# ScalarE's copies of transposed queries and keys, moved between the two sets of exponentials

### What does this kernel compute?

```python
def _layer(x, wqkv, qs, ksc, wo, lg, lb, w1, b1, w2, b2):
    h = shift_token(x)
    q, k, v = jnp.split(h @ wqkv, 3, axis=-1)          # then to heads
    q, k = rotary_xpos(l2norm(q) * qs, l2norm(k) * ksc)
    # each window of 64 queries looks at its own and the window before
    sim = jnp.einsum('bhwid,bhwjd->bhwij', bq, bk)
    sim = jnp.where(mask, -jnp.finfo(sim.dtype).max, sim)
    attn = jax.nn.softmax(sim, axis=-1)
    out = jnp.einsum('bhwij,bhwjd->bhwid', attn, bv)
    x = x + o @ wo
    ...                                                # layer norm, gated feed-forward
    return x
```

### What was edited?

`copy_qk(k + 2)`, two copies of 128x512 from PSUM, stands behind `exponentials(k + 1, 0)` and ahead of `exponentials(k + 1, 1)` in ScalarE's program, where it stood behind both. Nothing else is changed.

```diff
                 if is_unit(k + 1):
                     exponentials(k + 1, 0)
-                    exponentials(k + 1, 1)
                 if is_unit(k + 2):
                     copy_qk(k + 2)
+                if is_unit(k + 1):
+                    exponentials(k + 1, 1)
                 if is_unit(k + 3):
                     squares(k + 3)
```

### What did one profiled run look like?

How to read it: one execution, slowest core, us unless ns; L and a number is a source line. 1 busy time by engine, 2 the same in 40 slices (tenths; PEclk the granted TensorE clock), 3 DMA queues, 4 the chain that set the end, 5 groups by cost and what they waited for, 6 DMA issues and landing times. The chain is left out here.

```text
span 1730.5 us, 30612 instructions
## 1 busy us (share of the span) xinstructions
PE 1320.2 (76%) x9787; PEld 889.0 (51%) x9851; DVE 1208.1 (70%) x3201; ACT 990.3 (57%) x2258; POOL 710.7 (41%) x782
## 2 busy tenths in 40 slices
PE   2377788567888889898889888886389999450984
PEld 1134444335566555566656566564256666340873
DVE  5788888457888777777667888874467777730663
ACT  4755555346776776777676677774344535530551
POOL 1367777633333343333323333331222323445465
PEclk9667776778999999999999999997689989755997
DMA  2000000201111101111110111110014101003210
GB/s 56 0 0 1 1 1 1 101 16 23 29 23 23 26 20 25 29 23 29 23 26 21 26 29 23 23 26 21 0 53 123 32 16 31 2 22 116 66 53 14
DMA packets 44495, 50.78 MB, mean 29 GB/s; under 512 B 21025, under 2 KB 32163, under 8 KB 44210
## 3 DMA queue, kind: packets, MB, share of 16 engines
q1 hardware_dynamic: 41554, 42.48, 9.5%
q0 software_dynamic: 2784, 6.35, 1.1%
HBM read 17.15 MB, written 11.97 MB: 17 GB/s over the span
## 5 line engine op out<-in xcount | busy, mean ns | idle before, releaser
L925 ACT ACTIVATE a_prob<-a_psS,a_nmax,a_rc 128x128 f32<-128x128 f32 x512 | 192.3, 456 | 154.0 <-DVE a_nmax L1114 153.0
L759 PE MATMUL a_psA<-s_wqkv,a_hT 128*128 128x512 f32 x384 | 189.8, 632 | 21.9 <-DVE a_o L1123 11.9
L1023 POOL TENSOR_TENSOR a_qr<-a_cq,a_sq_rot 128x512 f32<-128x512 f32 x64 | 81.5, 1273 | 298.2 <-DVE a_sq_rot L1089 298.2
L1112 DVE TENSOR_REDUCE a_mraw<-a_psS 128x4 f32<-128x512 f32 x128 | 87.7, 685 | 102.6 <-PE a_psS L778 102.3
L759 PEld LDWEIGHTS a_psA<-s_wqkv,a_hT 128*128 128x128 f32 x384 | 70.7, 197 | 101.6 <-issue 76.4
L399 POOL TENSOR_TENSOR s_root<-s_ss,con_sb 128x4 f32<-128x4 f32 x104 | 104.7, 1007 | 31.7 <-DVE s_ss L356 28.1
L854 PE MATMUL a_psT<-a_fnT,s_up 128*128 128x512 f32 x192 | 97.8, 633 | 22.5 <-issue 13.4
L1026 POOL TENSOR_TENSOR a_ck<-a_ck,a_sk_rot 128x512 f32<-128x512 f32 x64 | 81.6, 1275 | 75.5 <-DVE a_sk_rot L1089 75.5
L492 PE MATMUL s_psY<-s_hC,con_sb 128*128 128x320 f32 x208 | 110.7, 641 | 0.0
L1032 POOL TENSOR_TENSOR a_krn<-a_ck,a_rc 128x512 f32<-128x512 f32 x64 | 66.7, 1042 | 101.4 <-issue 94.0
L824 PE MATMUL a_psA<-a_v_skew,a_probT 128*64 128x65 f32 x1024 | 87.0, 229 | 27.0 <-ACT a_probT L932 26.4
(11 more groups left out here) (304 smaller groups left out, 3808.5 us busy)
## 6 DMA issues: line engine op xcount, KB each, us to landing
a_v_skew<-a_v SPq DMA_DIRECT2D x112, 130.0 KB, 2.4
by_expert<-s_pad SPq DMA_DIRECT2D x1, 5050.5 KB, 19.9
e_blk<-by_expert SPq DMA_DIRECT2D x39, 129.5 KB, 2.1
s_wts<-ew SPq DMA_DIRECT2D x8, 515.0 KB, 4.3
a_ft<-y_tok SPq DMA_DIRECT2D x16, 128.0 KB
a_ft<-y_tok SPq DMA_DIRECT2D x16, 127.0 KB
s_wqkv<-wqkv SPq DMA_DIRECT2D x1, 1536.0 KB, 9.0
s_Cs<-s_xc SPq DMA_DIRECT2D x8, 128.0 KB, 2.3
```

The lines of the kernel that those rows point to most:

```text
L759: pe.matmul(psA[:, i, :], h, w["wqkv"][:, layer(n), i, :], start=True, stop=True).then_inc(sem, 1)
L925: last = act.activation(prob[:, r, p, :], psS[:, r, p * P:(p + 1) * P], ACT.Exp, bias=nmax[:, r, p:p + 1], scale=rc[:, k % 4, h:h + 1])
L1023: pool.tensor_tensor(qr[:, :], cq[:, :], sq_rot[:, :], ALU.add).then_inc(S.qr, 1)
L1112: step(dve, dve.tensor_reduce(mraw[:, r, :], psS[:, r, :].rearrange("p (h c) -> p h c", h=PAIRS), AX.X, ALU.max, negate=True), S.mraw, 2 * ...
```

### How long did it take before?

| | |
|---|---|
| measured times | 1733.26, 1743.89, 1744.88 us (median 1743.89) |
| the profiled execution's own time | 1732.27 us |
| its span in the profile | 1730.5 us |
| busy over the span | PE 76%, DVE 70%, ACT 57%, POOL 41% |
| exponentials (L925, ACT, 512 of them) | 192.3 us busy, 154.0 us idle before them, 153.0 us of it until VectorE's maxima (L1114) |
| 800 to 846 us (four steps) | PE 42.37, DVE 36.06, ACT 31.23, POOL 15.94 us busy; PE clock 1.00 |

### What happened to the run time?

| | before | after |
|---|---|---|
| measured times | 1732.88, 1733.26, 1743.89, 1744.88 us | 1717.37, 1719.39, 1719.53, 1725.53 us |
| median | 1738.58 us | 1719.46 us |
| time of the profiled execution | 1732.27 us | 1725.53 us |
| exponentials (ACT) | 192.3 us busy, 153.0 us waiting for VectorE's maxima | 194.8 us busy, 146.0 us |
| copies of the probabilities, idle until TensorE's transposes | 27.0 us | 15.2 us |

The ratio is 0.99 with a 95% interval of 0.9862 to 0.9939: the kernel is 1% faster, 17 us, and the attention stage alone is 16.6 us shorter in the two traces. The two profiled executions differ by less than that, 6.7 us.

The account below looks back on a forecast made before the run. Attention steps of about 11 us were a ring through four engines, none full. TensorE gains of 0.15 and some 0.2 us plus ScalarE's gaps made 0.6 us a turn, at most 9.6 us, taken as 8: 1736 us, range 1722 to 1750.

Parts of the forecast that it names:

- the side: Whole kernel: faster, by 8 us or 0.45%; chances 0.12 faster by over 1%, 0.79 within 1%, 0.09 slower by over 1%.
- That inputs are ready and the copies fill the gap: ScalarE between the two exponential sets: key transposes end at 802.94, first exponentials about 803.78, so copies fill 0.17 us.
- That the gap is worth 0.12 to 0.17 us, in two steps of a turn: ScalarE ahead of the second exponentials: the two steps without a TensorE gain each give 0.12 to 0.17 us.
- That 16 turns are like the one I looked at: Attention stage: 0.6 us gained in a turn of four steps, counted for 16 turns, 9.6 us at most.
- That the earlier keys free two blocks of TensorE, of which 0.15 and some 0.2 us get through: TensorE: keys about 1.5 us earlier end waits of 0.52 and 0.45 us a turn; VectorE's work limits one gain to 0.15.
- That the sum is a turn's gain times 16: Attention stage: 0.6 us a turn in 16 turns, 9.6 us at most, taken as 8 us.
- That the later second set costs nothing: Second exponentials end about 0.9 us later, at 818.5 in the tightest step; TensorE's second half of transposes starts near 819.1.
- The feared case: Step with only 0.6 us of other work ahead of TensorE's transposes exposes 0.9 us in 16 turns: +14 us, 1758 us.

Follow-up runs that it names:

- the last experiment: On top of the whole change with GpSimd's bias addition moved, GpSimd's power moved behind its scaling of the keys; ratio 0.9931, median 1722.36 us.

### Why was the prediction wrong?

The kernel was forecast to gain 8 us, to 1736 us with a range of 1722 to 1750, and most likely to stay within 1%. It took 1719.46 us, with a ratio of 0.99, some 17 us: the side was right, the size half of what came. The forecast was also counted from 1743.89 us, the median of three times, which was 5.3 us above the median of the four in the result; so of the 16.5 us between forecast and time about a third is the starting point, and the rest a gain taken too small.

**The main cause** is the idle time of ScalarE ahead of the second set of exponentials, now filled by copies that were ready. With the queries' copy alone put there, the keys left behind, the steady turns took 49.69 and 50.43 us against 49.70 and 50.41 us with the whole change, and 50.49 and 51.48 us before. With both copies in the middle of the second set, where they fill no gap, the turns took 50.52 and 51.50 us and the kernel 1.0021 times the time before. What the filled gap hands on are earlier squares: VectorE's wait for them fell from 9.2 to 0.8 us with the change and with the queries' copy alone, and stayed at 9.5 us with the copies in the middle of the set. No run fills the gap without bringing a copy earlier, so in the longer turns, the only ones in which TensorE waited for the queries' copy, a share of the earlier queries isn't excluded.

**That inputs are ready and the copies fill the gap**: right. Behind the first set both copies ran without a wait.

**That the gap is worth 0.12 to 0.17 us, in two steps of a turn**: this is the term that was mis-sized most. I took the idle time that the row shows, and counted it only where no earlier keys were counted. The engine hides 0.12 us of an instruction's tail when the next one is ready, so two sets in a row take 1.67 us from start to start with the gap and 1.38 us without: 0.29 us. Cut into four stretches, from the first exponentials of one step to those of the next, the turn of 50.49 us gained 0.24 us in its second (10.97 to 10.73), 0.28 in its third (13.35 to 13.07) and 0.27 in its fourth (14.00 to 13.73), 0.79 in all, where 0.6 was the most I allowed, 0.35 of it for the keys.

**That 16 turns are like the one I looked at**: wrong. In seven of the 13 steady turns (those behind the first eleven steps, whose lengths repeat) the gap at the head of the second stretch is 0.96 us, since GpSimd's addition of a bias holds VectorE's product for the second maxima. There the change gained 0.51 us in that stretch (11.95 to 11.44), and 1.07 us a turn; the rest of the gap was lost in waiting for VectorE, which the same hold had made late. With that addition moved away, the same turns took 50.65 us without the change and 49.85 with it, 0.80 apart.

**That the earlier keys free two blocks of TensorE, of which 0.15 and some 0.2 us get through**: the waits of 0.52 and 0.45 us did go, but in the steady turns they brought nothing that the gap doesn't explain. A turn's first stretch takes 12.17 us before (802.28 to 814.45) and 12.16 after (794.16 to 806.32). VectorE's product there ends when GpSimd's scaling of the keys does, 15.2 us behind the mark of the turn (the inverse norms at 799.21 and 791.08 us) in both kernels. When that scaling was moved ahead of the power before it, another VectorE instruction was held for 0.99 instead of 0.17 us, VectorE had no idle time from one step's maxima to the next, and the exponentials still started 15.3 us behind the mark. So VectorE, with its holds, sets this stretch.

**That the sum is a turn's gain times 16**: it left the ends out. The 13 steady turns give six times 0.79 and seven times 1.07, 12.2 us; the seven steps ahead of them give 2.1 us, the last steps 2.0 us, and the very first 0.3. That is the 16.6 us of the traces. In the seven steps the change's gain is only partly the gap's: with the queries' copy alone they gained 1.1 us, and with both copies in the middle of the second set 1.2 us. In the last turn the early keys do count: no projection is left to cover the wait. TensorE's timeline there, before and then after:

```profile
1163.14 4.54 PE L866 MATMUL a_psT<-s_w,a_hid 128*128 128x128 f32 x24 [3.61 <-ACT a_kT L942]
```
```profile
1147.42 2.95 PE L866 MATMUL a_psT<-s_w,a_hid 128*128 128x128 f32 x24 [2.70 <-DVE a_hid L1160]
```

The block started 0.9 us sooner behind the turn's mark and was 1.6 us shorter, at a granted clock of 1.00 over the block and not 0.63. With the queries' copy alone early, the last steps gained 0.3 us and not 2.0. The shorter idle time ahead of the block is not enough to keep the clock: in the kernel in which GpSimd's bias addition and its power were moved too, the idle time was the same 2.70 us, the block took 4.58 us at a granted clock of 0.63, and the last steps gained 0.9 us. So about 1.1 of the 2.0 us hang on a clock that the same idle time kept in one kernel and not in another. Nothing in the forecast stands for that part.

```profile
1145.27 4.58 PE L866 MATMUL a_psT<-s_w,a_hid 128*128 128x128 f32 x24 [2.70 <-DVE a_hid L1160]
```

**That the later second set costs nothing**: right. Its exponentials end some 0.7 us later against the first set, and over the whole kernel TensorE waited for them once, for 0.6 us. The feared case, 14 us slower, needed that wait in 16 turns.

### What carries over to other kernels?

A wait between two pieces of work on an engine costs its idle time and the overlap that back-to-back instructions have; read it from start to start (1.67 against 1.38 us here), not from the idle column (0.17). Ready work put in such a gap is worth at most the gap: one copy of 0.47 us brought the same turns as two. A longer gap may be worth less than it measures, if what caused it has made another engine late as well: here a gap of 0.96 us gave 0.51 us. And look at more than one turn of a periodic kernel before multiplying: the length of all turns is a row apart, and here it had two values, 50.49 and 51.48 us.

### What did the hardware show that I had not expected?

A VectorE product of two SBUF tensors of 128x4 took 0.16 us alone and 0.67, 0.91 or 0.99 us beside a GpSimd instruction, and ended 0.02 to 0.03 us behind it each time (613.91 and 613.88, 806.29 and 806.27 us; the statistic of the last experiment 803.72 and 803.70 us). The maxima of 128x512, for which VectorE reads PSUM, were not stretched: they took 0.68 us beside the bias addition and 0.68 us alone. The lost time is in the instruction's duration, not in idle time, so VectorE's waits don't name it. The Trainium skill, "SBUF — State Buffer", section "Who interferes with whom", states that a VectorE instruction with two SBUF inputs contends with a GpSimd instruction that reads SBUF, and that one with at most one SBUF input does not, outside the modes in which VectorE uses two ports. The traces agree in the rows named here.
